# Linear attention and ternary feed-forward in one launch: masks one slot ahead, a reordered opening and a clip shared with ScalarE

## The edit

- GpSimd makes one mask in every slot, two chunks ahead, where odd slots made two (of the next chunk and the one after) and even slots none. One power of the input norm moves behind the first two masks.
- ScalarE takes the logarithm of the gates ahead of the input norm of a later chunk.
- Of every four weight tiles, the one with n % 4 == 2 is clipped from below by ScalarE in a second pass, Relu(w - BIGM + 1), which leaves max(round, -1) + 1; VectorE does the rest in one instruction, min 2, add -1, in place of two.
- The opening: the K projection of chunk 3 goes ahead of the first gates; the centring of the output weight's tiles 28 to 31 leaves slot 0; the first exponentials go ahead of two casts and a norm; and unloads and reductions of K move forward.
- In a slot the first of the last clips goes ahead of the sum of the gates' logarithms.

```diff
--- before.py
+++ after.py
@@ -293,6 +293,7 @@
 
 
     sum_at = {c: list(range(5 * (c - 1), min(64, 5 * c))) for c in range(1, 14)}
+    clipped_by_scalar = lambda n: n % 4 == 2
 
     Q0, Q1 = 14, 29
     round_mid, round_end, clip_mid, clip_end = {}, {}, {}, {}
@@ -516,10 +517,11 @@
                                    base=0, channel_multiplier=-1), mask_done)
 
         q.wait_ge(vec_const, 1)
-        for c in range(7):
+        for c in range(6):
             pow_in(c)
         mask(0)
         mask(1)
+        pow_in(6)
         for c in range(NTT + 1):
             if c == NTT - 1:
 
@@ -536,11 +538,9 @@
             if c >= 1:
                 q.wait_ge(v_out, c)
                 L.done(q.tensor_tensor(smo[:, 1:2], smo[:, 0:1], mhalf[:], ALU.pow), r_out)
-            if c % 2 and c + 1 < NTT:
-                mask(c + 1)
             if c + 7 < NTT:
                 pow_in(c + 7)
-            if c % 2 and c + 2 < NTT:
+            if c + 2 < NTT:
                 mask(c + 2)
 
         for c in range(NTT + 2):
@@ -699,10 +699,10 @@
         in_transposes(3)
         tb += 1
         k_proj(2)
+        k_proj(3)
         gates(0)
         in_transposes(4)
         tb += 1
-        k_proj(3)
         for pc in range(4):
             qv_proj(0, pc)
             qn += 1
@@ -973,6 +973,13 @@
             k = 64 + n
             e.wait_ge(wr_ready, n + 1)
             L.settle()
+            if clipped_by_scalar(n):
+
+                if n >= 4:
+                    e.wait_ge(wqo_st[n % 4], 16 * (n // 4))
+                L.done(e.tensor_scalar(wqo[n % 4][:], wst[k % 6][:], 2.0, -1.0, ALU.min, ALU.add,
+                                       saturate=False), fw_q)
+                return
             step(e.tensor_scalar(wst[k % 6][:], wst[k % 6][:], -BIGM, 1.0, ALU.add, ALU.min))
             if n >= 4:
                 e.wait_ge(wqo_st[n % 4], 16 * (n // 4))
@@ -1070,6 +1077,7 @@
         step(e.memset(mhalf[:], -0.5))
         step(e.memset(mmagic[:], -MAGIC))
         step(e.memset(bigm[:], BIGM))
+        step(e.memset(smo[:, 2:3], 1.0 - BIGM))
         L.done(e.memset(Sbf[:], 0.0), vec_const)
         e.wait_ge(glb_in, 16)
         for cc in range(2):
@@ -1115,17 +1123,19 @@
         ln_in_a(5)
         unload_xT(4)
         ln_in_b(5)
+        k_reduce(3)
+        gate_max(1)
         centre_w(24)
         centre_w(25)
-        k_reduce(3)
-        gate_max(1)
+        gate_z(1)
+        gate_lr(1)
         unload_xT(5)
-        gate_z(1)
-        ln_in_a(6)
-        gate_lr(1)
-        ln_in_b(6)
         centre_w(26)
         centre_w(27)
+        ln_in_a(6)
+        ln_in_b(6)
+        for n in range(28, 32):
+            centre_w(n)
         for c in range(NTT + 1):
             p, i = c // 2, c % 2
             gating = c < NTT and i == 0 and p + 1 < NP
@@ -1158,9 +1168,6 @@
                 shrink_state(c)
             for n in clip_mid.get(c, []):
                 quant_tile(n)
-            if c == 0:
-                for n in range(28, 32):
-                    centre_w(n)
             if c + 6 < NTT:
                 unload_xT(c + 6)
             if c < NTT:
@@ -1175,9 +1182,11 @@
                 gate_z(p + 2)
             if c + 7 < NTT:
                 ln_in_b(c + 7)
+            for n in clip_end.get(c, [])[:1]:
+                quant_tile(n)
             if nextgate:
                 gate_lr(p + 2)
-            for n in clip_end.get(c, []):
+            for n in clip_end.get(c, [])[1:]:
                 quant_tile(n)
             for n in sum_at.get(c, []):
                 if summed_by_vector(n):
@@ -1256,6 +1265,11 @@
             k = 64 + n
             e.wait_ge(fw_in[k % 6], 16 * (k // 6 + 1))
             w = wst[k % 6][:]
+            if clipped_by_scalar(n):
+                step(e.activation(w, w, AF.Identity, bias=bigm[:], scale=swcol[:, n // 32:n // 32 + 1]))
+                L.settle()
+                L.done(e.activation(w, w, AF.Relu, bias=smo[:, 2:3]), wr_ready)
+                return
             L.done(e.activation(w, w, AF.Identity, bias=bigm[:],
                                 scale=swcol[:, n // 32:n // 32 + 1]), wr_ready)
 
@@ -1333,29 +1347,32 @@
         unload_k(1)
         cast_w(19)
         gate_norm(0)
+        unload_k(2)
         cast_w(21)
+        gate_log(0)
         ln_in_c(4)
-        gate_log(0)
         gate_rho(0)
         cast_w(23)
         gate_end(0)
-        unload_k(2)
+        unload_qv(0, 0)
+        unload_k(3)
+        for pc in range(1, 4):
+            unload_qv(0, pc)
         ln_in_c(5)
-        cast_centred(24)
-        cast_centred(25)
-        unload_k(3)
-        for pc in range(4):
-            unload_qv(0, pc)
+        unload_qv(0, 4)
+        unload_qv(0, 5)
         gate_norm(1)
         gate_log(1)
-        ln_in_c(6)
+        cast_centred(24)
+        unload_qv(0, 6)
         gate_rho(1)
-        for pc in range(4, 8):
-            unload_qv(0, pc)
+        cast_centred(25)
+        unload_qv(0, 7)
+        decay(0, 0)
+        decay(0, 1)
         cast_centred(26)
         cast_centred(27)
-        decay(0, 0)
-        decay(0, 1)
+        ln_in_c(6)
         for c in range(NTT + 1):
             p, i = c // 2, c % 2
             last = p + 1 >= NP
@@ -1391,10 +1408,10 @@
                     unload_qv(p + 1, 4 * i + 3)
             if i == 1 and c + 4 < NTT:
                 gate_norm(p + 2)
+            if i == 1 and c + 4 < NTT:
+                gate_log(p + 2)
             if c + 7 < NTT:
                 ln_in_c(c + 7)
-            if i == 1 and c + 4 < NTT:
-                gate_log(p + 2)
             for n in sums[:1]:
                 sum_tile(n)
             if i == 1 and c + 4 < NTT:
```

## The computation

```python
# x: (16, 2048, 1024); each core takes 2 sequences
def attn(x, Wq, Wk, Wv, Wo, W_gamma, b_gamma, W_lambda, b_lambda):   # 16 heads of 64
    q, k, v = proj(Wq), proj(Wk), proj(Wv)
    k = k / jnp.maximum(jnp.linalg.norm(k, axis=-1, keepdims=True), 1e-12)
    k_bar = k.mean(axis=-1)
    rho = (1.0 - sigmoid(W_lambda * k_bar + b_lambda)) * sigmoid(W_gamma * k_bar + b_gamma)
    def step(S, inp):
        q_t, k_t, v_t, rho_t = inp
        S = rho_t * S + (1.0 - rho_t) * einsum('bhv,bhk->bhvk', v_t, k_t)
        return S, einsum('bhv,bhvk->bhk', q_t, S)
    ys = scan(step, 0, (q, k, v, rho))
    return einsum('btd,ed->bte', ys, Wo)

def weight_quant(w):
    scale = 1.0 / jnp.clip(jnp.mean(jnp.abs(w)), 1e-5, None)
    return jnp.clip(jnp.round(w * scale), -1.0, 1.0) / scale

def ffn(x):                       # act_quant: 8-bit levels of each row
    h = act_quant(layernorm(x) * ln1_w + ln1_b) @ weight_quant(w1).T + b1     # 1024 -> 4096
    h = layernorm(gelu(h)) * ln2_w + ln2_b
    return act_quant(h) @ weight_quant(w2).T + b2                             # 4096 -> 1024

x = x + layernorm(attn(layernorm(x)))
x = x + layernorm(ffn(layernorm(x)))
```

## Baseline

| | before |
|---|---|
| median of 3 runs | 1898.47 us (1897.95 to 1963.69) |
| profiled execution: own time, span | 1900.4 us, 1898.7 us |
| PE busy, 0 to 950 us | 719.92 us |
| VectorE (DVE) busy, 500 to 550 us | 41.43 of 50 us |
| ScalarE (ACT) busy, 500 to 550 us | 34.10 of 50 us |
| GpSimd (POOL) busy, whole span | 154.8 us |
| granted TensorE clock, 500 to 550 us / 900 to 950 us | 0.93 / 1.00 |
| core spans | 1883.9 to 1898.7 us |

### Profiler output for the unedited kernel

The page is one execution under the profiler, slowest core; times in us unless marked ns, Lnnn a source line. Parts: engine busy times, 40 slices in busy tenths (PEclk is TensorE's granted clock), DMA queues, the critical chain, the costliest instruction groups (busy, mean ns, idle before and its releaser), DMA issues.

```text
span 1898.7 us, 33501 instructions; the slowest of 8 cores (1883.9 to 1898.7 us)
## 1 busy us (share of the span) xinstructions
PE 1654.7 (87%) x11058; PEld 906.6 (48%) x11058; DVE 1393.3 (73%) x2250; ACT 1027.1 (54%) x1812; POOL 154.8 (8%) x201
## 2 busy tenths in 40 slices
PE   2678888888777787645999999999999999999997
PEld 1455556554444554422445454444444545444443
DVE  4567677777888887734777777777777777777774
ACT  3467787776766767503444444444444444444442
POOL 0110111111111111100000000000000000000000
PEclk9899899998898999767999999999999999999998
DMA  9758898887887777893010101010101010101000
GB/s 291 244 168 242 259 279 278 271 263 212 233 226 225 216 215 223 214 231 121 23 40 29 40 28 38 30 41 28 45 23 45 23 45 23 45 23 45 23 23 23
DMA packets 76345, 241.90 MB, mean 127 GB/s; under 512 B 8720, under 2 KB 26256, under 8 KB 71696
## 3 DMA queue, kind: packets, MB, share of 16 engines
q1 hardware_dynamic: 75456, 236.09, 40.4%
q0 software_dynamic: 720, 3.67, 1.5%
HBM read 200.93 MB, written 42.47 MB: 128 GB/s over the span
## 4 chain that ended last, share of the span: by engine, by line
PE 56%; DVE 14%; DMA 10%; ACT 8%; issue 7%; SPq 2%; POOL 2%; DVEq 1%; ACTq 0%; POOLq 0%
PE F L787 23%; PE F1a L769 11%; PE F1b L769 11%; ACT s_E L1297 3%; DMA s_E<-lts 3%; DMA qw2s<-s_wqo 2%; DMA pts<-s_ltp 2%; PE TPb L751 2%; PE TPa L751 2%; POOL s_E L515 1%; DVE s_ksm L876 1%; PE F1a L773 1%; PE F1b L773 1%; PE KO L688 1%; DVE s_wst L976 1%
## 5 line engine op out<-in xcount | busy, mean ns | idle before, releaser
L787 PE MATMUL F<-s_w2r,s_qhfm 128*128 128x512 fp8e4 x2048 | 463.3, 379 | 0.5 <-ACT s_qhfm L1412 0.5
L787 PEld LDWEIGHTS F<-s_w2r,s_qhfm 128*128 128x128 bf16 x2048 | 195.2, 98 | 213.2 <-issue 1.8
L769 PE MATMUL F1a<-s_w1r,s_qxfm 128*128 128x512 fp8e4 x1024 | 246.8, 385 | 3.1 <-ACT s_qxfm L1412 3.1
L769 PE MATMUL F1b<-s_w1r,s_qxfm 128*128 128x512 fp8e4 x1024 | 241.9, 379 | 0.0
L688 PE MATMUL KO<-s_wo,s_Yfm 128*128 128x512 bf16 x512 | 141.8, 440 | 51.1 <-DVE s_ksm L876 47.5
L1297 ACT ACTIVATE s_E<-s_E,s_ebias 128x128 f32<-128x128 f32 x512 | 156.0, 388 | 41.8 <-POOL s_E L515 41.8
L1422 ACT ACTIVATE s_gel<-F1a,s_c1col 128x1024 f16<-128x1024 f32 x64 | 71.1, 1110 | 198.8 <-PE F1a L773 198.8
L769 PEld LDWEIGHTS F1a<-s_w1r,s_qxfm 128*128 128x128 bf16 x1024 | 101.2, 99 | 127.7 <-issue 10.2
L769 PEld LDWEIGHTS F1b<-s_w1r,s_qxfm 128*128 128x128 bf16 x1024 | 98.9, 98 | 113.5
L586 PE MATMUL KO<-s_wk,s_xnT 128*128 128x512 bf16 x480 | 133.3, 441 | 21.8 <-DVE s_xres L849 16.5
L984 DVE TENSOR_REDUCE s_sm<-s_gel 128x1 f32<-128x4096 f16 x32 | 141.4, 4420 | 3.8 <-DVE s_gel L1043 0.5
(11 more groups left out here) (172 smaller groups left out, 2662.4 us busy)
## 6 DMA issues: line engine op xcount, KB each, us to landing
s_E<-lts SPq DMA_DIRECT2D x32, 1024.0 KB, 8.7
s_wst<-w1T SPq DMA_DIRECT2D x64, 512.0 KB, 10.0
s_wst<-w2T SPq DMA_DIRECT2D x64, 512.0 KB, 9.3
s_xin<-x SPq DMA_DIRECT2D x32, 512.0 KB, 9.2
s_Pb<-pts SPq DMA_DIRECT2D x64, 256.0 KB, 10.2
s_xres<-x SPq DMA_DIRECT2D x32, 512.0 KB, 10.1
x2s<-s_xres SPq DMA_DIRECT2D x32, 512.0 KB, 8.6
s_xq<-x2s SPq DMA_DIRECT2D x32, 512.0 KB, 4.1
```

The lines of the kernel that those rows point to most:

```text
L769: i = e.matmul(F1[n % 2][:, half * 512:(half + 1) * 512], qxfm[c % 2][:, kc * 128:(kc + 1) * 128], w1r[:, lo:lo + 512], start=(kc == 0), s ...
L787: i = e.matmul(F2[:, eh * 512:(eh + 1) * 512], qhfm[:, kc * 128:(kc + 1) * 128], w2r[:, kc * D + eh * 512:kc * D + (eh + 1) * 512], start= ...
```

## Measured

Faster: a run takes 2.2% less time than it did.

| | before | after |
|---|---|---|
| median of 4 runs | 1900.38 us (1897.95 to 1963.69) | 1858.16 us (1856.39 to 1905.96) |
| ratio after / before | | 0.978, 95% interval 0.9767 to 0.9794 |
| profiled execution: own time, span | 1900.4, 1898.7 us | 1858.98, 1856.7 us |
| VectorE busy, 450 to 650 us | 162.80 us | 176.35 us |
| ScalarE busy, 450 to 650 us | 138.00 us | 152.27 us |

The account below looks back on a forecast made before the run. No engine full in the first phase; a chain of waits through GpSimd's mask, ScalarE's exponentials and K's reductions bounds it. 16 - 3 + 2.5 + 4 + 2 = 21.5 us, taken as 15: likeliest 1883 us, 8 in 10 within 1863 to 1903.

Parts of the forecast that it names:

- the order around the gates' sum: Slots of the first phase: the earlier logarithm of the gates was to gain 2 us in all.
- 0 to 1 us a pair, hidden in most: Slots of the first phase: gain per pair from the gates' earlier logarithm, counted as 2 us in all.
- the opening: Ahead of and in slot 0: casts, a norm and four centrings moved off the first work, 4 us gained.
- Masks: Mask made a slot earlier: 16 us gained in the late stage, 3 us lost in the stage before it.
- the price of 2 us a pair: Chunks 14 to 29, 8 pairs: a mask wait of about 3 us a pair goes, 2 us counted, 16 us.
- the mask beside VectorE's work: Late stage: the earlier mask runs beside VectorE's clipping, one reason to count 2 of about 3 us a pair.
- the held norm: Stage before the late one: output norm held until the mask ends, 0.5 us more over 6 pairs, 3 us lost.
- Clip: 16 passes move from VectorE to ScalarE: half of 11 us gained, about 3 us given back, 2.5 us net.
- The strongest way to slower: Held output norm delays K projection and gates 4 us a pair in 8 to 14 pairs; ends near 1930 us.
- The halving of the sum: Whole first phase: 21.5 us of terms taken as 15 us, since several engines bound slots at nearly the same time.

## Review

### Why the prediction was wrong

The kernel takes 0.978 of the time of before, 42 us less; 15 us less were forecast, with a range down to 35 us less (1863 us), and the measured 1858.16 us lies below it. The direction was right. Two terms of the sum were far too small and one was far too large.

**Main cause, missed: the order around the gates' sum, 2 us forecast, 20 measured.** In each pair of slots ScalarE used to do the input norm of a later chunk, for which it had to wait, ahead of the gates' logarithms, and VectorE stood still for those logarithms: 29.0 us in 14 pairs. With the logarithms first, and one clip placed on VectorE in the gap, 6.7 us were left. Putting only this order back made the changed kernel 20 us slower (ratio 0.9885 against 0.978, uncertain by 5 us), with VectorE's wait at 28.7 us again. Moving only the logarithm in the kernel before made it 11 us faster (0.994, interval 0.9916 to 0.9965), with that wait at 14.0 us. The step that failed is "0 to 1 us a pair, hidden in most": VectorE stood 2.2 us for the logarithms in nearly every pair of the kernel before, about 1.1 us a pair of it went with the earlier logarithm alone, and 11 of these 15 us were gained. The clip ahead of the sum, behind which the other 1.0 us goes in the pairs that have clips, got no term in the forecast at all.

**Nearly as large, mis-sized: the opening, 4 us forecast, 16 measured.** With the old opening put back the changed kernel took 0.9866 of the time of before. The forecast priced the casts ahead of the first exponentials and the centrings, but not the queues ahead of those. TensorE stood 5.99 us for the gates' first sum with the K projection of chunk 3 ready behind it, and then ran that projection in 5.35 us at a granted clock of 0.67 instead of 3.61 us at 1.00. It stood another 10.0 us in two waits for unloads of q and v that ScalarE had queued behind norms and casts. In the new order the last unload came at 78.74 instead of 91.84 us, VectorE's first product 8.4 us earlier (at 90.88 instead of 99.29), and the first output norm's power 14.3 us earlier (at 109.99 instead of 124.34 us on the profiled cores). The four centrings taken out of slot 0 lie between the last two; what each part is worth was not tried. Nothing later took the start back.

**Masks, too large: 16 us less 3 us forecast, about 4 measured.** ScalarE's wait for the mask fell from 41.8 to 4.8 us, as forecast. But with two masks in odd slots again, and a wait of 47.1 us, the kernel was only 4 us slower, and the masks a slot ahead alone, on the kernel before, showed no gain (1905.65 and 1909.09 us against a median of 1905.38 us). The step that failed is the price of 2 us a pair, net of what the earlier mask itself costs. Compared with the kernel with the masks put back, the changed one has VectorE stand 18 us less in the slots (mean of eight cores), so there was something to gain; but VectorE works 12 us longer, because more of its small instructions meet a mask on GpSimd. Those that took over 1 us rose from 6 to 15. Within the waits, VectorE's wait ahead of the K reductions fell from 36.3 to 8.0 us, and that for the output norm's power, which the earlier mask holds up, rose from 1.5 to 12.1 us. The forecast had named both effects, the mask beside VectorE's work and the held norm. It took about 1 us a pair off for the first together with the K projection close behind, and 3 us in all for the second.

**Clip: about right.** 2.5 us forecast, 5 us measured (ratio 0.9805 with all tiles clipped by VectorE), uncertain by 4 us. Sixteen Relu passes of 1149 ns took 18.4 us of ScalarE.

**The strongest way to slower** was that the held output norm would cost 4 us a pair. VectorE does wait 9 to 11 us more for it over the whole phase, but that is below 1 us a pair.

**The halving of the sum.** The terms came to 21.5 us and were cut to 15, since several engines bind at nearly the same time. Measured one at a time by putting them back, the four parts cost 16, 4, 5 and 20 us, 45 in all for a whole of 42, so they nearly add, and the runs give the cut no ground. It is not what failed first: the uncut sum gives 1877 us, still 19 us above the measured time. That the errors of the terms had opposite signs and partly cancelled is luck.

What stays open: how the 20 us of the gates' order divides between the logarithm and the clip in the gap. In slots 14 to 26 the logarithm alone took 6.5 us off (300.0 to 293.5) and both together 11.4 (293.6 to 282.2), which points to some 5 us for the clip, but these are stages of different kernels. Nor is it shown that the 20 us come through VectorE's idle time alone: the gates' sum also comes earlier for TensorE, whose wait for it was 7.7 us with the old order back and 2.1 us in the changed kernel. And the granted clock between 450 and 650 us rose from 0.90 to 0.93; whether that is a cause of the shorter slots or an effect, no run separates.

### What to carry to other kernels

Price a reordering by the waits of the engine with the least room, net of the waits and the longer instructions that it brings there, and look at every instruction that stands behind the moved one in each queue: a short operation whose result that engine waits for goes ahead of a long one that itself has to wait, and independent work goes into the gap that is left. A long wait of an engine with room (41.8 us of ScalarE here) says little of the gain, even on the chain of waits: VectorE's own wait behind it fell by 28 us here, and the early mask took most of that back on VectorE. Ask which chain ends next, and whether the move lengthens it. In an opening, a list of queue heads that wait while ready work stands behind them is worth more than the operations counted.

### What the runs showed of the hardware

While a mask of 2.0 us ran on GpSimd, small instructions of VectorE (1 to 64 columns, all operands in SBUF) took up to 2.0 us instead of 0.15 to 0.23, as at 573.08 us in the timeline after, where the mask had started at 573.03. The small product of the input norm, a median of 158 ns, reached 1876 ns once the mask was started right behind GpSimd's power for the same norm, and never passed 160 ns between 110 and 780 us with the masks in their old place. So moving work on a nearly idle engine (GpSimd, 8% busy) made the busiest helper work 12 us more over the slots.

Not every instruction is held up. The product of the scores with E, one input of which is in PSUM, started four times beside a mask in the changed kernel and kept its 0.68 us.

The Trainium skill, page "SBUF — State Buffer", section "SBUF: two separate sides", says that VectorE and GpSimd share one pair of ports, that some instructions of VectorE need it, and that it is held exclusively, so that the other "fully blocks". The trace agrees: in the changed kernel the long small instructions end within 0.08 us of the mask, as at 575.10 us against 575.03.
